# Another placing of rotations, ternary quarters and jobs over the attention units of a fused layer

**Profile.** How to read it: one execution, slowest core, us unless ns; L and a number is a source line. 1 busy time by engine, 2 the same in 40 slices (tenths; PEclk the granted TensorE clock), 3 DMA queues, 4 the chain that set the end, 5 groups by cost and what they waited for, 6 DMA issues and landing times.

```text
span 1277.3 us, 18532 instructions; the slowest of 8 cores (1250.9 to 1277.3 us)
## 1 busy us (share of the span) xinstructions
PE 1099.9 (86%) x5416; PEld 513.2 (40%) x5416; DVE 755.2 (59%) x1685; ACT 525.1 (41%) x982; POOL 165.4 (13%) x285
## 2 busy tenths in 40 slices
PE   0679779888998998998998998898967569999997
PEld 0334334433444444443443443344433124444443
DVE  3533544669778778778878778769765421211121
ACT  2323322346556556556556556556643510000000
POOL 2000000111111111111111121120120002211121
PEclk9999889889998998998998999999988589999999
DMA  9934203495995884994997997996799845985452
GB/s 192 239 84 141 107 9 67 80 197 107 180 206 102 200 186 102 200 186 103 185 197 130 189 191 140 174 162 150 152 146 203 194 105 136 231 268 155 142 161 87
DMA packets 254371, 197.50 MB, mean 155 GB/s; under 512 B 185016, under 2 KB 213816, under 8 KB 252224
## 3 DMA queue, kind: packets, MB, share of 16 engines
q1 hardware_dynamic: 204848, 109.23, 41.5%
q0 software_dynamic: 47520, 79.74, 28.1%
q10 hardware_dynamic: 1904, 7.34, 2.0%
HBM read 131.22 MB, written 41.98 MB: 136 GB/s over the span
## 4 chain that ended last, share of the span: by engine, by line
PE 66%; DMA 12%; DVE 8%; issue 8%; ACT 2%; SPq 2%; POOL 0%; another core or an unknown queue 0%; DVEq 0%; ACTq 0%; POOLq 0%
PE ps_j L637 12%; PE ps_t L637 11%; PE ps_s L758 9%; PE ps_t L735 5%; PE ps_j L758 4%; PE ps_t L758 4%; PE ps_s L717 4%; PE ps_s L718 4%; PE ps_s L637 4%; PE ps_s L623 3%; DMA wf<-WF 3%; PE ps_j L735 3%; DVE nmx L959 3%; DMA wv<-WV 2%; DMA pt<-es 2%
## 5 line engine op out<-in xcount | busy, mean ns | idle before, releaser
L1074 ACT ACTIVATE es<-ps_s,nmx 128x128 bf16<-128x128 f32 (+15 forms) x128 | 149.2, 1165 | 220.7 <-DVE nmx L959 199.1
L959 DVE TENSOR_REDUCE nmx<-ps_s 128x1 f32<-128x128 f32 (+15 forms) x128 | 164.9, 1288 | 77.5 <-PE ps_s L720 77.5
L1062 ACT ACTIVATE eg<-kpb,nmg,qp 128x128 bf16<-128x128 bf16 (+14 forms) x120 | 148.7, 1239 | 78.0 <-DVE es L975 78.0
L717 PE MATMUL ps_s<-kT,qT 128*128 128x512 bf16 (+2 forms) x320 | 119.8, 374 | 64.9 <-ACT es L1074 62.9
L637 PE MATMUL ps_t<-xnT,qf 128*128 128x512 bf16 x512 | 118.4, 385 | 10.7 <-DMA qf<-tern 10.7
L718 PE MATMUL ps_s<-kT,qT 128*128 128x512 bf16 (+2 forms) x320 | 117.9, 380 | 0.0
L637 PE MATMUL ps_j<-xnT,qf 128*128 128x512 bf16 x512 | 115.7, 379 | 0.0
L637 PE MATMUL ps_j<-xnT,wq 128*128 128x512 bf16 x480 | 112.0, 388 | 0.0
L637 PE MATMUL ps_t<-xnT,wq 128*128 128x512 bf16 x480 | 110.4, 384 | 0.0
L975 DVE TENSOR_TENSOR es<-es,eg 128x128 bf16<-128x128 bf16 (+15 forms) x128 | 92.8, 725 | 13.7 <-DVE es L973 0.5
L986 DVE TENSOR_TENSOR yb<-ps_s,yb 128x512 f32<-128x512 f32 x32 | 20.0, 683 | 118.3 <-PE ps_s L758 118.1
(11 more groups left out here) (161 smaller groups left out, 1654.3 us busy)
## 6 DMA issues: line engine op xcount, KB each, us to landing
xt<-X SPq DMA_DIRECT2D x16, 1024.0 KB, 9.7
wf<-WF POOLq DMA_DIRECT2D x32, 512.0 KB, 7.1
xy<-XT SPq DMA_DIRECT2D x64, 256.0 KB, 5.3
y_dram<-xy POOLq DMA_DIRECT2D x64, 256.0 KB, 4.9
yb<-y_dram SPq DMA_DIRECT2D x64, 256.0 KB, 5.9
OUTT<-yb POOLq DMA_DIRECT2D x64, 256.0 KB, 3.8
cs<-CS SPq DMA_DIRECT2D x36, 256.0 KB, 4.6
wq<-WQ POOLq DMA_DIRECT2D x32, 256.0 KB, 8.6
```

Of the source, the lines that this page charges most:

```text
L717: pe.matmul(o, q0, kT[:, k0:k0 + w], start=True, stop=False)
L959: ve.reduce_max(nmx[s % 2][:], ps_s[:, b0:b0 + (s % NT + 1) * 128], AX.X, negate=True).then_inc(v_mx, 1)
L1062: ac.activation(e[:, 0:kl - 128], kpb[h % 2][:, 0:kl - 128], AF.Exp, bias=nmg[:, s:s + 1], scale=qp[:, s:s + 1], accum_out=sm[:, 2:3])
L1074: ac.activation(es[s % 3][:, 0:kl], ps_s[:, b0:b0 + kl], AF.Exp, bias=nmx[s % 2][:], accum_out=sm[:, 0:1]).then_inc(a_es, 1)
```

**Starting point.**

| core 7, profiled execution | busy us | share of the span |
|---|---|---|
| TensorE matmuls (PE) | 1099.9 | 86% |
| VectorE (DVE) | 755.2 | 59% |
| ScalarE (ACT) | 525.1 | 41% |
| GpSimd (POOL) | 165.4 | 13% |

**Computes.**

```python
xn = layernorm(x)                              # x: (8, 2048, 2048), per core T = C = 2048
q, k = rope(xn @ Wq), rope(xn @ Wk)            # 8 query heads, 2 key/value heads, DH = 256
v = xn @ Wv
out = softmax(causal(q @ k.T / 16)) @ v
geo = softmax(causal(qp[:, None] * kp[None, :])) @ v   # qp, kp: first 3 dims dotted with a direction
out = out + s_h * (geo - out)                  # = (1 - s_h) * softmax part + s_h * geo part
attn = concat_heads(out) @ Wo
thr = 0.7 * mean(abs(weight), axis=-1)
ffn = xn @ ternary(weight, thr).T + bias       # ternary: +1 above thr, -1 below -thr, else 0
return x + attn + ffn
```

**Modification.** Extra work is placed by new rules. Rotations of the next head's blocks stand at qt 8 and 10 (before: 8 and 12). The four ternary pieces of an odd tile stand at qt 0, 1 (two) and 3 (before: 2 to 5), those of an even tile at qt 7 (two) and 9 (two) (before: 9 to 12). F jobs stand at qt 2 to 5 and 12 to 15, Q jobs of the next head at 6 to 11 (before: mixed from qt 4 on). Row sums, loads and turns of ternary tiles move with them, and turned tiles have two buffers. The scaling of both softmaxes takes the reciprocal sum and the head scale as two scalar operands of one instruction, and the small product of the two goes. One mask in float32 goes, and one small table becomes bfloat16.

```diff
 def main_job(s):
     if s >= NU:
         return None
     h, qt, g, j = unit(s)
     if qt < 2:
         return ("Q", h, 3, qt)
+    if qt < 6:
+        return ("F", 2 * h, qt - 2)
     if h == H - 1:
-        k = qt - 2 if qt < 6 else qt - 3 if 7 <= qt < 11 else None
-    elif g == 0:
-        k = j - 2
-    elif j < 2:
-        k = 2 * g + j
-    else:
-        return ("Q", h + 1, g - 1, j - 2)
-    return None if k is None else ("F", 2 * h + k // 4, k % 4)
+        return ("F", 2 * h + 1, qt - 6) if qt < 10 else None
+    return ("Q", h + 1, (qt - 6) // 2, qt % 2) if qt < 12 else ("F", 2 * h + 1, qt - 12)
...
 def rope_at(s):
...
-    if j == 0 and g >= 2 and h < H - 1:
-        return (h + 1, g - 2)
+    if qt in (8, 10) and h < H - 1:
+        return (h + 1, (qt - 8) // 2)
...
-def tern_step(s):
+def tern_steps(s):
...
-    if 1 <= qt <= 5:
-        return 2 * h + 1, qt - 2
-    if 8 <= qt <= 12 and h < H - 1:
-        return 2 * h + 2, qt - 9
-    return None
+    odd = {0: [0], 1: [1, 2], 3: [3]}
+    even = {7: [0, 1], 9: [2, 3]}
+    if qt in odd:
+        return 2 * h + 1, odd[qt]
+    return (2 * h + 2, even[qt]) if qt in even and h < H - 1 else None
...
+def tern_sum(s):
...
+    return {6: 2 * h + 2, 15: 2 * h + 3}.get(qt)
...
-    return {6: (2 * h + 2, 0), 7: (2 * h + 2, 1), 13: (2 * h + 3, 0), 14: (2 * h + 3, 1)}.get(qt)
+    return {4: (2 * h + 2, 0), 5: (2 * h + 2, 1), 13: (2 * h + 3, 0), 14: (2 * h + 3, 1)}.get(qt)
...
 def tern_turn(s):
...
-    return 2 * h + 1 if qt == 6 else 2 * h + 2 if qt == 14 and h < H - 1 else None
+    return 2 * h + 1 if qt == 4 else 2 * h + 2 if qt == 10 and h < H - 1 else None
...
-        qf = new("qf", C, BF16)
+        qf = [new(f"qf{k}", C, BF16) for k in range(2)]
...
             def turn_tern(o):
                 sp.wait_ge(v_q, 5 * o + 5)
-                if o >= 1:
-                    sp.wait_ge(p_job, JOB[("F", o - 1, 3)] + 1)
-                sp.dma_start(out=qf[:].rearrange("p (c n) -> p c n", n=128), in_=tern[:],
-                             transpose=True).then_inc(d_qf, 16)
+                if o >= 2:
+                    sp.wait_ge(p_job, JOB[("F", o - 2, 3)] + 1)
+                sp.dma_start(out=qf[o % 2][:].rearrange("p (c n) -> p c n", n=128), in_=tern[:],
+                             transpose=True).then_inc(d_qf[o % 2], 16)
...
                 if join:
-                    ve.wait_ge(v_sm, 3 * u + 2)
-                    ve.tensor_tensor(sm[:, 6:8], sm[:, 4:6], hs2[:, 2 * h:2 * h + 2], ALU.mult
-                                     ).then_inc(v_sm, 1)
-                if join:
-                    ve.wait_ge(v_sm, 3 * u + 3)
-                    ve.tensor_scalar(g_[:, 0:kl], g_[:, 0:kl], sm[:, 7:8], None, ALU.mult).then_inc(v_sc, 1)
-                    ve.tensor_scalar(e[:, 0:kl], e[:, 0:kl], sm[:, 6:7], None, ALU.mult).then_inc(v_sc, 1)
+
+                    ve.wait_ge(v_sm, 2 * u + 2)
+                    ve.tensor_scalar(g_[:, 0:kl], g_[:, 0:kl], sm[:, 5:6], hs2[:, 2 * h + 1:2 * h + 2],
+                                     ALU.mult, ALU.mult).then_inc(v_sc, 1)
+                    ve.tensor_scalar(e[:, 0:kl], e[:, 0:kl], sm[:, 4:5], hs2[:, 2 * h:2 * h + 1],
+                                     ALU.mult, ALU.mult).then_inc(v_sc, 1)
...
                 if rope_at(s):
                     rope(("q",) + rope_at(s))
-                if tern_step(s) and tern_step(s)[1] >= 0:
-                    ternary(*tern_step(s))
+                if tern_steps(s):
+                    for k in tern_steps(s)[1]:
+                        ternary(tern_steps(s)[0], k)
...
+            row_sum(1)
...
-                if tern_step(s) and tern_step(s)[1] < 0:
-                    row_sum(tern_step(s)[0])
+                if tern_sum(s):
+                    row_sum(tern_sum(s))
```

More of the change, by code:

```diff
@@ L45, in host_constants @@
     d["maskS"] = m.astype(bfd)
-    d["maskG"] = m.astype(np.float32)
     return d
@@ L144, in tern_step @@
     h, qt, _, _ = unit(s)
-    if 1 <= qt <= 5:
-        return 2 * h + 1, qt - 2
-    if 8 <= qt <= 12 and h < H - 1:
-        return 2 * h + 2, qt - 9
-    return None
+    odd = {0: [0], 1: [1, 2], 3: [3]}
[4 more added lines that the diff above has]
+def tern_sum(s):
+    if s >= NU or unit(s)[0] == H - 1:
+        return None
+    h, qt, _, _ = unit(s)
+    return {6: 2 * h + 2, 15: 2 * h + 3}.get(qt)
 def tern_load(s):
@@ L253, in build_program @@
     inp("maskS", [128, 128], BF16)
-    inp("maskG", [128, 128], F32)
     ap["OUTT"] = nc.dram_tensor("OUTT", [C, T], F32, kind="ExternalOutput").ap()
@@ L311, in build_program @@
         maskS = new("maskS_sb", 128, BF16)
-        maskG = new("maskG_sb", 128, F32)
         hs = new("hs_sb", H, F32)
@@ L322, in build_program @@
         tqb = new("tqb", 4, F32)
-        cm = new("cm", 2 * NT * H, F32)
+        cm = new("cm", 2 * NT * H, BF16)
         sums = [new(f"sums{k}", 8, F32) for k in range(2)]
@@ L368, in build_program @@
         d_kpb = [sem(f"d_kpb{k}") for k in range(2)]
-        d_qf = sem("d_qf")
+        d_qf = [sem(f"d_qf{k}") for k in range(2)]
         d_x = [sem(f"d_x{k}") for k in range(3)]
@@ L415, in _ @@
         def _(sp):
-            for dst, src in ((ident, "ident"), (dirs, "dirs"), (maskS, "maskS"), (maskG, "maskG"),
+            for dst, src in ((ident, "ident"), (dirs, "dirs"), (maskS, "maskS"),
                              (hs, "HS"), (bias, "BIAS")):
@@ L651, in f_part @@
                 _, o, tb = key
-                by_block(key, lambda c: qf[:, c * 128:(c + 1) * 128], c0, c1,
-                         lambda: pe.wait_ge(d_qf, 16 * (o + 1)))
+                by_block(key, lambda c: qf[o % 2][:, c * 128:(c + 1) * 128], c0, c1,
+                         lambda: pe.wait_ge(d_qf[o % 2], 16 * (o // 2 + 1)))
             def qp_job(key):
@@ L663, in qp_job @@
                 m.then_inc(p_job, 1)
-            pe.wait_ge(d_const, 16 * 6)
+            pe.wait_ge(d_const, 16 * 5)
             for tt in range(NT + 1):
@@ L790, in _ @@
         def _(ve):
-            ve.wait_ge(d_const, 16 * 6)
+            ve.wait_ge(d_const, 16 * 5)
             hs2v = hs2[:].rearrange("p (a b) -> p a b", b=2)
@@ L935, in diagonal @@
                 ve.scalar_tensor_tensor(gd[u % 2][:], kpb[h % 2][:, qt * 128:(qt + 1) * 128],
-                                        qp[:, u:u + 1], maskG[:], ALU.mult, ALU.add).then_inc(v_gd, 1)
+                                        qp[:, u:u + 1], maskS[:], ALU.mult, ALU.add).then_inc(v_gd, 1)
             diagonal(0)
@@ L961, in _ @@
                 if join:
-                    ve.wait_ge(v_sm, 3 * u + 1)
+                    ve.wait_ge(v_sm, 2 * u + 1)
                     ve.reciprocal(sm[:, 4:6], sm[:, 0:2]).then_inc(v_sm, 1)
@@ L1012, in row_sum @@
                 if o >= 1:
-                    ac.wait_ge(d_qf, 16 * o)
+                    ac.wait_ge(d_qf[(o - 1) % 2], 16 * ((o - 1) // 2 + 1))
                 ac.activation(tern[:], wf[:], AF.Abs, accum_out=thr[:, 0:1]).then_inc(a_abs, 1)
@@ L1105, in _prepare @@
         "CS": _CONSTS["CS"], "ident": _CONSTS["ident"],
-        "dirs": _CONSTS["dirs"], "maskS": _CONSTS["maskS"], "maskG": _CONSTS["maskG"],
+        "dirs": _CONSTS["dirs"], "maskS": _CONSTS["maskS"],
     }
```

**After the run.** The kernel now needs 2.9% more time.

The changed kernel takes 1311.12 us (median of 4 runs, 1302.82 to 1340.5) against 1278.0 us before (median of 4, 1269.86 to 1342.43). The ratio is 1.0288 (95% interval 1.0232 to 1.0345), so it is slower. Some executions of any of these kernels run in a slower state, in which the cores of a die show a lower granted clock; ratios leave them out, medians and ranges hold all runs. The profiled execution took 1302.82 us; its slowest core is core 1 with a span of 1301.3 us, and the cores lie between 1285.7 and 1301.3 us.

A forecast was written before the change was run, and what follows sets the result against it. TensorE was taken to bound the attention loop, busy 598 of 645 us, pausing mostly behind VectorE. Savings of 31 (exponential waits), 12 (clock dips) and 6 us (turned-tile wait) made 49: 1278.6 - 49 = 1230 us, range 1203 to 1264.

The forecast's parts named there:

- the earlier start of the turn: Last head: a second home for turned tiles lets the turn start earlier, saving 6 of a 10.7 us wait.
- The rival: Units 12 to 15: input loads queue behind stores, seven heads each stall like the 10.7 us; 1305 us; slower by over 2% 0.08.
- VectorE's part: Wide units, 260 to 960 us: moving rotation and ternary pieces out saves three quarters of 41.2 us of TensorE waits (31).
- the shorter row operations of these units: Units 0, 1, 3 and 7 to 10 take the moved work, as row operations are shorter there; no separate size.
- The clock: Half-clock dips behind TensorE's pauses cost some 18 us over seven heads; two thirds (12 us) would be saved.
- The scaling by two scalars: Softmax scaling on VectorE: losing its rate was called a smaller risk; a two-operand ternary comparison ran 1024 float32 elements in 0.75 us.

**Why the prediction was wrong.**

I forecast 1230 us, faster; it became 1311 us, slower by 2.9%.

**The main cause.** The transfers behind one turn came late. The change issues the turn of each odd ternary tile in the slot of unit 4 instead of unit 6. There it stands in SyncE's queue ahead of the input load of the FFN job of unit 5 and of the turned probabilities that unit 6 needs, and it runs while GpSimd's second pair of Wq loads (issued under 1 us before it in most heads) and two loads of FFN weight rows keep the DMA engines full (in head 7 loads of Wo do). It landed 9 to 22 us after its start on core 1, against 6 to 10 us before the change. All engines stood still for the input load and the probabilities behind it: TensorE waited 71 us on one core for turned probabilities, once per head, where it had waited 7 us. Its span grew by 43 us: waits for turned data by 57 us, while waits for exponentials fell by 23. The early place had no use in heads 0 to 6, where the changed kernel first reads the odd tile at unit 12. With the turn two units later (and the even tile a little behind it), and all FFN jobs and weight loads where the change puts them, that wait was 13 us on the same core and the kernel took 0.995 of the time of the kernel before (0.990 to 1.000) instead of 1.029. With the turn left at unit 4 and the second Wq pair cut to a sixteenth, the turn landed after 6 to 8 us on that core and the time was 0.993; with the weight rows cut instead it landed after 9 to 19 us and the time was 0.998; with the turn itself cut to a sixteenth one run took 1249.8 us against a median of 1272.0 before. So the loss needs the full turn, its place and moment, and the loads beside it together; of the two loads the Wq pair delays it more. Place in the queue and moment of issue were moved together and not apart; the turn was not tried on another queue.

The Trainium skill ("DMA: Bandwidth & Descriptors", section "Queues, rings and completion order") says that each DMA engine takes turns between the queues it has work for, packet by packet, and takes up what stands in one queue in its order, though a later write may finish before an earlier one. The traces agree in what they show: loads on GpSimd's queue stretched the same turn on SyncE's queue from 6.4 us (Wq pair cut) to 18.6 us (head 2, core 1), and the two transfers behind the turn landed just after it (at 477.9 and 478.3 us; the turn at 476.3 us). The alternation of packets itself is in no run here.

**The step that failed.** The prediction took the earlier start of the turn only as a gain, worth 6 of a 10.7 us wait for a turned tile in the last head, and put its cost at nothing. That wait did go. What it never asked is what the turn is put in front of; the cost there was 71 us of waiting on core 1. The trace of the kernel before had the sign: behind the 10.7 us wait stood a turn that landed 14.8 us after its start, with loads of Wo beside it, and the input loads for units 3 to 5 go through the same queue.

**The rival was near, but in another place.** It was named that input loads would queue behind stores at units 12 to 15, that turned probabilities would come late and that each head would gain a stall near 10 us, giving 1305 us. The stall and its size were right (3 to 16 us per head on core 1). The place was not: up to 960 us on core 1 the long pauses all stood at unit 6, and the queue was held at units 4 and 5 by a turn, not by stores. That its 1305 us comes so near to 1311 is in good part luck. Slower had been given 8 chances in 100.

**VectorE's part was right in kind, too large in size.** Taking rotations and ternary pieces out of the wide units was to give back 31 of 41 us of waiting for exponentials. On core 1, in the same stretch, these waits fell from 43.1 to 22.9 us, so 20. The pauses of 2 to 3 us went; in their place came 35 short ones of at most 1.0 us. Of these 21, with some 18 of the 22.9 us, stand at units 10 to 12, where the row maximum comes late behind the rotations and ternary pieces that now stand at units 8 to 10. The prediction counted on the shorter row operations of these units; they are not short enough.

**The clock.** Some 12 us were to come from fewer dips. The mean granted clock fell instead from 0.950 to 0.935 on core 1, as the new pauses of 3 to 16 us were followed by stretches at 0.50 to 0.56. In the run whose odd turns carried a sixteenth of their bytes the same core had 0.964, above the 0.950 of before. So with most of the new pauses gone the clock did rise, as forecast; how much of that is owed to VectorE was not separated.

**The scaling by two scalars** kept its rate, as expected: 0.81 us for 2048 elements against 0.75 with one scalar, 0.31 against 0.25 for 128. VectorE's total fell only from 755.2 to 751.2 us, and none of it decided the time.

**What to carry to other kernels.**

When a transfer is issued earlier, look at what is behind it in its queue and what the other queues move at that moment; a transfer that is early for its own reader can make everything behind it late. Here one turn ahead of an input load and the probability turns cost more than all the stalls that the new placement took away. Before moving it, read the landing time of that transfer in each place it already has: it varied from 4 to 15 us in the kernel before.

**What the runs showed of the hardware.**

- A second scalar operand cost about as much at the narrowest as at the widest form: the two scalings went from 254 to 309 ns and from 249 to 310 ns at 128 elements, from 753 to 810 ns and from 748 to 806 ns at 2048. Over all widths the means rose by 54 and 59 ns, which took back most of what the dropped small product (153 ns) freed.
- The same DMA turn of one ternary tile, 128 x 2048 bf16, landed after 4.4 to 4.7 us in the even tiles of the changed kernel at unit 10, and after up to 21.5 us at unit 4 of the same core (core 1).
- Issuing it held SyncE's queue for 1.4 to 11.0 us on core 1, so it can delay even the start of what is behind it: 7.3 us in head 2. In head 7 its issue took 1.4 us, and the load behind it took 5.4 us to issue instead.
